# A sixth mask table, a third pair's weights split elsewhere, and VectorE's order in two kinds of turns (graph attention and a ternary feed-forward layer, one core)

## The chip, the cores and the metric

The kernel runs on one core of one Trainium2 chip. The metric is the device time in microseconds, lower is better. The median of three runs stands for it.

## What is computed

384 nodes with 1024 features go through one graph attention layer and one feed-forward layer with ternary weights, each with a layer norm before it and a residual sum behind it.

```python
x = x + gnn(layernorm(x), edges, edge_type, edge_type_weights, ...)
x = x + ffn(layernorm(x), W1, b1, W2, b2)

# gnn: N = 384, H = 16 heads of 64
q, k, v = x @ wq.T + bq, x @ wk.T + bk, x @ wv.T + bv
q2, k2, v2 = q @ wiq.T + biq, k @ wik.T + bik, v @ wiv.T + biv     # split into heads
mask = full((N, N), -inf); mask[src, dst] = softplus(edge_type_weights)[edge_type - 1]
mask[diagonal] = where(isneginf(diagonal), w[3], diagonal)
out = softmax(q2 @ k2.T / 8 + mask) @ v2                            # per head
return out @ wo.T + bo

# ffn: quantize(W) = clip(round(W / (mean(|W|) + 1e-5)), -1, 1)
return relu(x @ quantize(W1).T + b1) @ quantize(W2).T + b2
```

There are 12672 edges. Several can name the same cell of the mask; the last of them wins.

## The kernel before

**Precision.** A matrix product in the attention part takes three passes: every operand is split into a high part (w_hi, a rounded copy) and a low part (w_lo, the value less the high part), and high x high, high x low and low x high are summed. So every slab of weights (128 x 1024, 512 KB) that SyncE loads into one of three slots of `raw` is first copied (w_hi) and then subtracted (w_lo). In the first projections ScalarE copies and VectorE subtracts. GpSimd does both for later pairs.

**The mask.** The 12672 edges are 99 chunks of 128 (`CH`). VectorE finds which edge wins its cell (compare, in blocks of nine chunks, with keys that SyncE broadcasts into `probs`), and GpSimd writes chunk after chunk with an indirect DMA into tables in HBM of 384 x 384 values (line 451). Chunk c goes to table `TABLE_OF[c]`, round robin over `TABLES` = 5, and waits until the last chunk of the same table has landed. Later chunks win over earlier ones within one table, and tables of later chunks win over the others. Table 0 starts from the diagonal and minus infinity (`first_table`), the others from zeros. SyncE reads each table back when all its chunks have landed: first the 128 rows of part 0 of every table (line 358), then the other two parts of each table in one DMA (line 360). Table 0 goes to `mask_n`, the others into halves of `hT_hi` and `hT_lo`, which are free then. `make_mask(n)` lays the tables of part n over `mask_n[:, n]` with one predicated copy for each table from 1 on, on VectorE (line 897).

**The turns.** The second projections (queries and keys) and the attention go by pairs of heads: PAIRS = 8, in TURNS = 11 turns of `stage2(i)`. In turn i TensorE projects pair i in six pieces, scores pair p = i - 2 in three pieces of two tiles, transposes ("turns") the softmax rows of p, and multiplies by the values for f = i - 3. From turn 8 on the projections' places hold parts of the output projection. Each engine has an order written out by hand, all in order:

- TensorE: projection piece 0, score 0, piece 1, turn tiles 4 and 5 of f, score 1, piece 2, values of f, turn tiles 0 and 1 of p, piece 3, score 2, pieces 4 and 5, turn tiles 2 and 3 of p. Score 1 waits until VectorE has masked the first two tiles (score_max), score 2 for the next two; a tile is turned when it is `normed`.
- VectorE (`mask_scores` adds the mask and takes the row's maximum, `norm` divides by the sum): the order of the diff below. In turn 1 it makes mask part 0 after the query's bias, and part 1 at the end; part 2 stands before the fifth tile of pair 0 (turn 2).
- ScalarE: exponentials (`exp`), the high parts of projections (`project_out`) and turned tiles, and between them the absolute values and sums (`magnitudes`, line 555) of the feed-forward weights that SyncE streams into four buffers. In turn 2 one stream stands before the third exponential.
- GpSimd: after its last scatter it splits pair i + 1's two slabs for i = 1 to 7 (`split_slot`, lines 460 and 462: a copy and a subtraction each), and the output projection's slab in slot 1 behind the first two. Pairs 0 and 1 are split by ScalarE and VectorE.
- SyncE: in its turn 2 it issues the table reads, and behind them the slabs of pair 3 and the streams of turn 2.

After the turns come the residual, the second layer norm and the feed-forward part, 32 steps of ternary products that TensorE runs without a gap.

Of the kernel before, what the change touches and what calls it, by code (L numbers as in the profile page):

```python
# [44 lines left out]
TABLES = 5  # L45
# [15 lines left out]
WO_FIRST = 3  # L61
# [27 lines left out]
def gnn_ffn_kernel(nc, x, edge_rows, edge_cols, edge_w, w_slabs, biases, bo, ffn_slabs, b1, b2, out):  # L89
# [3 lines left out]
    with ctx:  # L93
# [90 lines left out]
        def table_part(t, n):  # L184

            return (mask_n, *table_sb)[t][:, n]
# [35 lines left out]
        rest_in = sem("rest_in")  # L222
# [25 lines left out]
        def w2_ready(eng, i, j):  # L248

            if i < 2:  # L250
                eng.wait_ge(w_lo_made, STAGE2 + 2 * i + j + 1)
            else:
                eng.wait_ge(pool_lo, 2 * i + j - 2 - (i == 2))

        @block.sync
        def _(sp):
# [86 lines left out]
            for i in range(1, PAIRS + 1):  # L343
                for j in range(2):
                    fetch_pair(i, j)
                    if i <= PAIRS:
                        for _ in range((G_PAIRS[i - 1] + 1 - j) // 2):
                            fetch_gamma(next(gammas))
                if i == 2:

                    sp.wait_ge(slab_done, STAGE1)
                    def table_dram(t, n, till):

                        return tables[t][n * P * N:till * P * N].rearrange("(n p m) o -> p n (m o)", n=till - n, p=P)

                    for t in range(TABLES):
                        sp.wait_ge(scattered[t], 16 * SIZES[t])
                        sp.dma_start(table_part(t, 0), table_dram(t, 0, 1)[:, 0]).then_inc(table_in[t], 16)
                    for t in range(TABLES):
                        sp.dma_start((mask_n, *table_sb)[t][:, 1:NT], table_dram(t, 1, NT)).then_inc(rest_in, 16)  # L360
            for k in range(3, KO):

                slot = WO_IN_SLOT[k % 3]
                if k < 6:
                    sp.wait_ge(pool_lo, (WO_FIRST, 2 * PAIRS - 2, 2 * PAIRS - 1)[k - 3])
# [29 lines left out]
        def _(pool):  # L395
# [74 lines left out]
            for i in range(1, PAIRS):  # L470
# [4 lines left out]
                if i == 1:  # L475
                    split_slot(1, KO + 4, STAGE2)

            for k in WO_BY_POOL:
                pool.wait_ge(w_hi_made, STAGE2 + 4 + k - 2)
# [17 lines left out]
        def _(eng):  # L497
# [93 lines left out]
            def split_pair(j):  # L591

                slot = (2, 0)[j]
                eng.wait_ge(raw_in[slot], 16 * (KO + 4 + j))
                eng.wait_ge(slab_done, STAGE2 + 1 + j)
# [39 lines left out]
            def stage2(i):  # L635
# [30 lines left out]
                if i == 0:  # L666
                    split_pair(0)
# [12 lines left out]
                if i == 0:  # L680
                    split_pair(1)
# [45 lines left out]
        def _(dve):  # L727
# [161 lines left out]
            def make_mask(n):  # L889
                if n == 0:  # L890
                    dve.wait_ge(table_in[0], 16)
                else:
                    dve.wait_ge(rest_in, 16 * TABLES)
# [9 lines left out]
            def mask_scores(p, k):  # L903

                if 0 <= p < PAIRS:
                    if p == 0:
                        if k == 4:
                            make_mask(2)
# [47 lines left out]
            def split_pair(j):  # L956

                slot = (2, 0)[j]
                dve.wait_ge(w_hi_made, STAGE2 + 3 + j)
# [36 lines left out]
            def stage2(i):  # L996
# [22 lines left out]
                if i == 0:  # L1019
                    split_pair(0)  # L1020
# [4 lines left out]
                if i == PAIRS:  # L1025
                    dve.wait_ge(w_hi_made, STAGE2 + 4 + 3)
                    v.tensor_tensor(wo_lo[:, 2], raw[:, WO_IN_SLOT[2]], wo_hi[:, 2].bitcast(F32),
                                    ALU.subtract).then_inc(wo_lo_made[2], 1)
# [6 lines left out]
                norm(p, 2)  # L1035
                norm(p, 3)
                project_out(i, 1)
                if i == 0:
                    split_pair(1)
                if i == LAG - 1:  # L1040
                    make_mask(1)
# [75 lines left out]
        def _(pe):  # L1117
# [68 lines left out]
            def out_part(y, kos):  # L1186
# [12 lines left out]
                for ko in kos:  # L1199
                    pe.wait_ge(pv_lo, ko + 1)  # L1200
                    if ko < 3:
                        pe.wait_ge(pool_lo, (WO_FIRST, 2 * PAIRS - 2, 2 * PAIRS - 1)[ko])
# [231 lines left out]
```

## Time and profile before

| | us |
|---|---|
| median of 3 runs (513.69 to 515.68) | 513.78 |
| the profiled execution | 516.0 |
| its span, first to last instruction | 514.3 |
| TensorE busy | 472.5 |
| VectorE busy | 347.3 |
| ScalarE busy | 318.2 |
| GpSimd busy | 199.7 |
| feed-forward loops, about 340 to 514 | 174 |

The span is the time between the first and the last instruction of the profiled execution; its own time is measured around it. Busy times of engines overlap. An engine that is idle costs nothing unless TensorE or the end waits for it. PEclk in the profile is the share of TensorE's full clock that was granted: 1.00 is 2.4 GHz, 0.50 is 1.2 GHz.

### The profile page before, as it was taken

How to read it: one execution, taken by the hardware profiler on the slowest of the kernel's cores; microseconds unless marked ns; L12 is line 12 of the kernel's file. 1: busy time of each engine (PE TensorE's matmuls, PEld its weight loads, DVE VectorE, ACT ScalarE, POOL GpSimd, SP SyncE). 2: the span in 40 equal slices, each digit the busy share in tenths (PEclk: the TensorE clock that was granted, in tenths of full speed). 3: DMA queues.
4: the chain of work that ended last, by engine and by line, in shares of the span. 5: the costliest groups of instructions: out<-in, count | busy, mean ns of one | idle time of the engine just before them, and what ended most of it. 6: DMA issues, size and time to landing. Idle time of an engine off the chain costs nothing.

```text
span 514.3 us, 8164 instructions
## 1 busy us (share of the span) xinstructions
PE 472.5 (92%) x2611; PEld 364.1 (71%) x2611; DVE 347.3 (68%) x804; ACT 318.2 (62%) x547; POOL 199.7 (39%) x170
## 2 busy tenths in 40 slices
PE   0999999999999568999999799889999999999992
PEld 0999999998889457899888487765555555555550
DVE  4997677666534678787877877877576656565642
ACT  7545878776665046789887455165656565656551
POOL 4678877777776934464457300001011000000001
PEclk9999999999999779999999899999999999999997
DMA  7996999999984745537563702116766675666513
GB/s 278 347 389 245 400 397 378 353 342 381 334 309 130 247 196 195 186 144 245 189 227 118 245 2 83 41 42 206 235 191 215 181 224 180 212 193 213 191 41 122
DMA packets 37732, 113.75 MB, mean 221 GB/s; under 512 B 7174, under 2 KB 11340, under 8 KB 37708
## 3 DMA queue, kind: packets, MB, share of 16 engines
q1 hardware_dynamic: 34540, 113.41, 63.2%
q0 software_dynamic: 3168, 0.06, 0.4%
q8 instruction: 11, 0.18, 0.1%
q14 instruction: 13, 0.11, 0.1%
HBM read 108.82 MB, written 4.62 MB: 221 GB/s over the span
## 4 chain that ended last, share of the span: by engine, by line
PE 54%; DMA 21%; issue 7%; POOL 7%; DVE 6%; ACT 3%; SPq 1%; POOLq 0%; DVEq 0%; ACTq 0%
DMA mask_table<-value,cell 17%; PE bank L1336 16%; PE bank L1369 16%; POOL mask_table L451 6%; PE bank L1132 5%; PE bank L1134 4%; PE bank L1133 4%; PE bank L1278 3%; PE bank L1250 3%; PE bank L1261 3%; DMA mask_table<-zeros 1%; DMA hT_lo<-mask_table 1%; DMA rows_i<-in_edge_rows 1%; DVE mask_n L897 1%; DVE pT_lo L929 1%
## 5 line engine op out<-in xcount | busy, mean ns | idle before, releaser
L451 POOL DMA_INDIRECT mask_table<-value,cell x99 | 110.9, 1120 | 37.3 <-issue 22.1
L984 DVE SCALAR_TENSOR_TENSOR tern<-stream,thr,sgn 128x1024 f16<-128x1024 f32 x64 | 79.5, 1281 | 20.2 <-PE bank L1369 18.4
L1336 PE MATMUL bank<-h_hi,tern 128*128 128x384 f16 (+2 forms) x272 | 83.6, 317 | 2.6 <-DVE h_lo L1066 2.6
L1336 PE MATMUL bank<-h_lo,tern 128*128 128x384 f16 (+2 forms) x272 | 83.6, 317 | 0.0
L555 ACT ACTIVATE stream<-stream 128x1024 f32<-128x1024 f32 x64 | 67.6, 1058 | 18.1 <-DMA stream<-in_ffn_slabs 17.5
L582 ACT ACTIVATE sgn<-stream,thr 128x1024 f16<-128x1024 f32 x64 | 69.8, 1134 | 2.4 <-DVE thr L974 2.4
L1134 PE MATMUL bank<-hT_hi,w_lo 128*128 128x384 f32 x184 | 61.5, 334 | 0.0
L1132 PE MATMUL bank<-hT_hi,w_hi 128*128 128x384 f32 x184 | 61.5, 334 | 0.0
L1133 PE MATMUL bank<-hT_lo,w_hi 128*128 128x384 f32 x184 | 61.5, 334 | 0.0
L1369 PE MATMUL bank<-tern,act_hi 128*128 128x512 f16 x192 | 57.3, 379 | 1.1 <-DVE act_lo L1097 1.1
L706 ACT ACTIVATE act<-bank,b1s,hs 128x384 f32<-128x384 f32 x32 | 21.5, 671 | 58.1 <-PE bank L1336 58.1
L1369 PE MATMUL bank<-tern,act_lo 128*128 128x512 f16 x192 | 57.3, 379 | 0.0
L602 ACT ACTIVATE probs<-probs,sm 128x384 f32<-128x384 f32 x48 | 29.2, 609 | 44.7 <-DVE sm L911 44.1
L783 DVE TENSOR_TENSOR w_lo<-raw,w_hi 128x1024 fp32r<-128x1024 f32 x33 | 40.4, 1223 | 19.0 <-ACT w_hi L539 19.0
L1132 PE MATMUL bank<-qkv_hi,w_hi 128*128 128x384 f32 x128 | 47.8, 374 | 5.5 <-POOL w_lo L462 5.5
L1097 DVE TENSOR_TENSOR act_lo<-act,act_hi 128x384 f16<-128x384 f32 x32 | 23.2, 725 | 43.4 <-ACT act_hi L710 43.4
L487 POOL TENSOR_TENSOR xs<-xs,b2r 128x1024 f32<-128x1024 f32 x3 | 7.1, 2358 | 98.3 <-ACT act L706 98.3
L1133 PE MATMUL bank<-qkv_lo,w_hi 128*128 128x384 f32 x128 | 44.5, 347 | 0.0
L1134 PE MATMUL bank<-qkv_hi,w_lo 128*128 128x384 f32 x128 | 44.3, 346 | 0.0
L492 POOL TENSOR_TENSOR xs<-xs,raw 128x512 f32<-128x512 f32 x2 | 2.5, 1270 | 104.7 <-ACT raw L722 104.7
L539 ACT ACTIVATE w_hi<-raw 128x1024 fp32r<-128x1024 f32 x34 | 35.9, 1056 | 11.2 <-PE bank L1134 6.1
L1336 PEld LDWEIGHTS bank<-h_hi,tern 128*128 128x128 f16 x272 | 26.6, 98 | 20.4 <-DVE h_lo L1066 3.0
(185 smaller groups left out, 1008.9 us busy)
## 6 DMA issues: line engine op xcount, KB each, us to landing
stream<-in_ffn_slabs SPq DMA_DIRECT2D x128, 512.0 KB, 4.5
raw<-in_w_slabs SPq DMA_DIRECT2D x56, 512.0 KB, 5.2
probs<-key_scratch SPq DMA_DIRECT2D x11, 576.0 KB, 7.2
mask_table<-zeros SPq DMA_DIRECT2D x4, 576.0 KB, 7.1
mask_table<-value,cell POOLq DMA_INDIRECT x99, 5.6
xs<-in_x SPq DMA_DIRECT2D x3, 512.0 KB, 5.0
out<-xs SPq DMA_DIRECT2D x6, 256.0 KB, 2.2
hT_hi<-mask_table SPq DMA_DIRECT2D x2, 384.0 KB, 4.5
```

The lines of the kernel that those rows point to most:

```text
L451: g.indirect_dma_start(out=tables[t], out_offset=bass.IndirectOffsetOnAxis(ap=cell[:, c:c + 1], axis=0), in_=value[:, c:c + 1], in_offset= ...
L539: a.activation(w_hi[:, s % 3], raw[:, s % 3], ACT.Copy).then_inc(w_hi_made, 1)
L555: a.activation(stream[:, g % 4], stream[:, g % 4], ACT.Abs, accum_out=gacc[:, g:g + 1]).then_inc(gamma_done, 1)
L582: a.activation(sgn[:, m, u], stream[:, 2 * m + u], ACT.Sign, bias=thr[:, m:m + 1]).then_inc(sgn_made, 1)
L602: a.activation(probs[:, k], probs[:, k], ACT.Exp, bias=sm[:, 0, k:k + 1], scale=-1.0, accum_out=sm[:, 2, k:k + 1]).then_inc(exped, 1)
L783: v.tensor_tensor(w_lo[:, s % 3], raw[:, s % 3], w_hi[:, s % 3].bitcast(F32), ALU.subtract).then_inc(w_lo_made, 1)
L984: v.scalar_tensor_tensor(out=tern[:, m, u], in0=stream[:, 2 * m + u], scalar=thr[:, m:m + 1], in1=sgn[:, m, u], op0=ALU.is_gt, op1=ALU.min ...
L1132: t_.matmul(outp, l_hi, r_hi, start=first, stop=False)
L1133: t_.matmul(outp, l_hi, r_lo, start=False, stop=False)
L1134: return t_.matmul(outp, l_lo, r_hi, start=False, stop=last)
L1336: ins = t_.matmul(bank[BANK_HID + u][:, at], tern[:, 0, u, ko * P:(ko + 1) * P], h[:, ko, at], start=(ko == 0 and part == 0), stop=(ko == ...
L1369: ins = t_.matmul(bank[BANK_Y + 2 * n + c][:], (act_hi, act_lo)[part][:, u, n * P:(n + 1) * P], tern[:, 1, u, c * 512:(c + 1) * 512], star ...
```

## The change

- `TABLES` is 6. The sixth table is read back into `probs[:, 3:6]`, which the keys leave and the fourth to sixth score tiles use later; SyncE waits for the last comparison before it (keys_used). Each part n of each table is now a DMA of its own: six for part 0, six for part 1, six for part 2, and each part has its own semaphore.
- ScalarE and VectorE split the third pair's slabs too (BY_POOL = 3). GpSimd splits the output slab in slot 1 right after the scatters, then the pairs from the fourth on.
- VectorE makes mask part 1 in turn 2 before the third score tile, where it was at the end of turn 1. In turn 2 it normalises tiles 0 and 1 before that mask, not behind score tiles 2 and 3.
- In turns 8 and later VectorE normalises tiles 2 and 3 right behind tiles 0 and 1, ahead of the value sums. In turn 8 the subtraction of an output slab (`wo_lo[:, 2]`) moves from before the turned tiles to behind the scores.

```diff
-TABLES = 5
+TABLES = 6
+BY_POOL = 3
-WO_FIRST = 3
+WO_FIRST = 1
+WO_SECOND = 2 * (PAIRS - BY_POOL) + 2
...
-            return (mask_n, *table_sb)[t][:, n]
+            return (mask_n, *table_sb, probs[:, NT:])[t][:, n]
...
-            if i < 2:
+            if i < BY_POOL:
                 eng.wait_ge(w_lo_made, STAGE2 + 2 * i + j + 1)
             else:
-                eng.wait_ge(pool_lo, 2 * i + j - 2 - (i == 2))
+                eng.wait_ge(pool_lo, 2 * (i - BY_POOL) + j + 2)
...
+                    sp.wait_ge(keys_used, BLOCKS)
                     for t in range(TABLES):
                         sp.wait_ge(scattered[t], 16 * SIZES[t])
                         sp.dma_start(table_part(t, 0), table_dram(t, 0, 1)[:, 0]).then_inc(table_in[t], 16)
-                    for t in range(TABLES):
-                        sp.dma_start((mask_n, *table_sb)[t][:, 1:NT], table_dram(t, 1, NT)).then_inc(rest_in, 16)
+                    for n in range(1, NT):
+                        for t in range(TABLES):
+                            sp.dma_start(table_part(t, n), table_dram(t, n, n + 1)[:, 0]).then_inc(rest_in[n - 1], 16)
...
-            for i in range(1, PAIRS):
+            split_slot(1, KO + 4, STAGE2)
+            for i in range(BY_POOL - 1, PAIRS):
                 split_slot(2, KO + 4 + i, STAGE2 + 2 * i + 1)
                 if i > LAG:
                     pv_low(i - LAG - 1)
                 split_slot(0, KO + 5 + i, STAGE2 + 2 * i + 2)
-                if i == 1:
-                    split_slot(1, KO + 4, STAGE2)
...
-                        if k == 4:
-                            make_mask(2)
+                        if k in (2, 4):
+                            make_mask(k // 2)
...
@@ VectorE, stage2(i) @@
+                if p == 0:
+                    norm(p, 0)
+                    norm(p, 1)
                 mask_scores(p, 2)
                 mask_scores(p, 3)
-                norm(p, 0)
-                norm(p, 1)
+                if p > 0:
+                    norm(p, 0)
+                    norm(p, 1)
+                if i >= PAIRS:
+                    norm(p, 2)
+                    norm(p, 3)
                 project_out(i, 0)
-                if i == 0:
-                    split_pair(0)
+                if i < BY_POOL - 1:
+                    split_pair(i, 0)
                 if i == LAG - 1:
                     make_mask(0)
                 pv_sum(f, 0)
                 pv_sum(f, 1)
-                if i == PAIRS:
-                    dve.wait_ge(w_hi_made, STAGE2 + 4 + 3)
-                    v.tensor_tensor(wo_lo[:, 2], ...).then_inc(wo_lo_made[2], 1)
                 turn(p, 0)
                 turn(p, 1)
                 mask_scores(p, 4)
                 mask_scores(p, 5)
                 if f >= PAIRS - 1 - LAG:
                     pv_low(f)
-                norm(p, 2)
-                norm(p, 3)
+                if i < PAIRS:
+                    norm(p, 2)
+                    norm(p, 3)
+                if i == PAIRS:
+                    dve.wait_ge(w_hi_made, STAGE2 + 2 * BY_POOL + 3)
+                    v.tensor_tensor(wo_lo[:, 2], ...).then_inc(wo_lo_made[2], 1)
                 project_out(i, 1)
-                if i == 0:
-                    split_pair(1)
-                if i == LAG - 1:
-                    make_mask(1)
+                if i < BY_POOL - 1:
+                    split_pair(i, 1)
```

ScalarE's `split_pair(i, j)` gets the same loop bound (turns 0 and 1).

## Rows read from the trace of the kernel before

**Rows 1.** The page: the span, and the scatters' group (busy us, mean ns, idle before).

```profile
span 514.3 us, 8164 instructions
...
L451 POOL DMA_INDIRECT mask_table<-value,cell x99 | 110.9, 1120 | 37.3 <-issue 22.1
```

**Rows 2.** Stretches: busy us of each engine, then granted clock, DMA share, GB/s.

```profile
168.00:173.00 5.00, 0.00 (x0) 0.00 (x0) 3.33 (x2) 0.52 (x1) 4.61 (x4) 0.94 0.48 127
173.00:179.00 6.00, 5.62 (x19) 4.78 (x20) 5.05 (x4) 0.00 (x0) 5.84 (x5) 0.50 0.98 326
...
180.00:184.00 4.00, 0.29 (x2) 0.00 (x0) 3.29 (x7) 0.27 (x1) 0.93 (x1) 0.83 1.03 421
184.00:189.00 5.00, 4.78 (x19) 3.84 (x20) 3.19 (x14) 4.45 (x12) 1.04 (x1) 0.50 0.34 138
...
292.00:295.00 3.00, 3.00 (x10) 2.06 (x10) 2.48 (x9) 0.09 (x1) 1.30 (x1) 0.50 0.14 56
```

**Rows 3.** Waits from 168 to 200 us: us in total, times, longest.

```profile
PE bank L1132 <- POOL w_lo L462: 5.5, 1, 5.5
...
PE bank L1250 <- DVE sm L911: 3.9, 1, 3.9
```

**Rows 4.** The timeline of GpSimd: start us, us, line, [idle before].

```profile
22.96 1.30 POOL L451 DMA_INDIRECT mask_table<-value,cell  x1 [1.61 <-issue]
...
120.87 1.04 POOL L451 DMA_INDIRECT mask_table<-value,cell  x1 [1.25 <-DMA mask_table<-value,cell]
...
168.59 0.97 POOL L451 DMA_INDIRECT mask_table<-value,cell  x1 [0.30 <-issue]
169.54 1.07 POOL L460 CAST w_hi<-raw 128x1024 fp32r<-128x1024 f32 x1
170.70 2.54 POOL L462 TENSOR_TENSOR w_lo<-raw,w_hi 128x1024 fp32r<-128x1024 f32 x1
```

**Rows 5.** Line 451 (min/median/max) and its landing; and the chain's row before 120.87.

```profile
L451 POOL DMA_INDIRECT mask_table<-value,cell x99: 969/972/1977, 23.0 to 168.6; - x99
...
DMA to landing us min/median/max: 2.1/5.6/7.2
...
113.08 7.02 DMA mask_table<-value,cell
```

**Rows 6.** The timeline of VectorE around the masks.

```profile
161.10 1.23 DVE L960 TENSOR_TENSOR w_lo<-raw,w_hi 128x1024 fp32r<-128x1024 f32 x1 [0.33 <-ACT w_hi L596]
...
171.10 2.58 DVE L897 COPY_PREDICATED mask_n<-hT_hi 128x384 f32<-128x384 int32 x1
...
182.03 1.21 DVE L897 COPY_PREDICATED mask_n<-hT_lo 128x384 f32<-128x384 int32 x2
...
190.20 2.30 DVE L897 COPY_PREDICATED mask_n<-hT_hi 128x384 f32<-128x384 int32 x2
...
194.96 0.61 DVE L920 TENSOR_SCALAR_CACHE_REDUCE probs<-probs,sm 128x384 f32<-128x384 f32 x1
```

**Rows 7.** Table reads, time to landing: line 358 (part 0), then line 360.

```profile
DMA to landing us min/median/max: 2.3/2.4/2.6
...
DMA to landing us min/median/max: 3.0/5.0/6.5
```

**Rows 8.** The timeline of SyncE's queue: the first read of line 360.

```profile
172.05 0.43 SPq L360 DMA_DIRECT2D mask_n<-mask_table  x1
```

**Rows 9.** The timeline of ScalarE: the fifth slab's copy, and a stream.

```profile
28.83 1.06 ACT L539 ACTIVATE w_hi<-raw 128x1024 fp32r<-128x1024 f32 x1 [2.31 <-DMA raw<-in_w_slabs]
...
184.94 1.04 ACT L555 ACTIVATE stream<-stream 128x1024 f32<-128x1024 f32 x1
```

**Rows 10.** The timeline of TensorE at the end of turn 8.

```profile
290.29 0.55 PE L1261 MATMUL bank<-ident,probs 128*128 128x128 f32 x3 [3.58 <-DVE probs L920]
```

**Rows 11.** The timeline of VectorE in the same turn.

```profile
285.32 1.71 DVE L1027 TENSOR_TENSOR wo_lo<-raw,wo_hi 128x1024 fp32r<-128x1024 f32 x1
...
290.88 1.28 DVE L994 TENSOR_TENSOR xs<-xs,bank 128x512 f32<-128x512 f32 x2
```

More of the change, by code:

```diff
@@ L221, in gnn_ffn_kernel @@
         table_in = [sem(f"table_in{t}") for t in range(TABLES)]
-        rest_in = sem("rest_in")
+        rest_in = [sem(f"rest_in{n}") for n in range(1, NT)]
         mask_made = [sem(f"mask_made{n}") for n in range(NT)]
@@ L364, in _ @@
                 if k < 6:
-                    sp.wait_ge(pool_lo, (WO_FIRST, 2 * PAIRS - 2, 2 * PAIRS - 1)[k - 3])
+                    sp.wait_ge(pool_lo, (WO_FIRST, WO_SECOND, WO_SECOND + 1)[k - 3])
                 else:
@@ L589, in split_out, with split_pair @@
                 a.activation(wo_hi[:, k - 3], raw[:, slot], ACT.Copy).then_inc(w_hi_made, 1)
-            def split_pair(j):
+            def split_pair(i, j):
                 slot = (2, 0)[j]
-                eng.wait_ge(raw_in[slot], 16 * (KO + 4 + j))
-                eng.wait_ge(slab_done, STAGE2 + 1 + j)
+                eng.wait_ge(raw_in[slot], 16 * (KO + 4 + i + j))
+                eng.wait_ge(slab_done, STAGE2 + 2 * i + 1 + j)
                 a.activation(w_hi[:, slot], raw[:, slot], ACT.Copy).then_inc(w_hi_made, 1)
@@ L892, in make_mask @@
                 else:
-                    dve.wait_ge(rest_in, 16 * TABLES)
+                    dve.wait_ge(rest_in[n - 1], 16 * TABLES)
                 for t in range(1, TABLES):
@@ L954, in project_out, with split_pair @@
                            bias[:, 3 + j, i:i + 1]).then_inc(proj_lo_made, 1)
-            def split_pair(j):
+            def split_pair(i, j):
                 slot = (2, 0)[j]
-                dve.wait_ge(w_hi_made, STAGE2 + 3 + j)
+                dve.wait_ge(w_hi_made, STAGE2 + 2 * i + 3 + j)
                 v.tensor_tensor(w_lo[:, slot], raw[:, slot], w_hi[:, slot].bitcast(F32),
@@ L1034, in stage2 @@
                     pv_low(f)
-                norm(p, 2)
-                norm(p, 3)
+                if i < PAIRS:
[3 more added lines that the diff above has]
+                    dve.wait_ge(w_hi_made, STAGE2 + 2 * BY_POOL + 3)
+                    v.tensor_tensor(wo_lo[:, 2], raw[:, WO_IN_SLOT[2]], wo_hi[:, 2].bitcast(F32),
+                                    ALU.subtract).then_inc(wo_lo_made[2], 1)
                 project_out(i, 1)
-                if i == 0:
-                    split_pair(1)
-                if i == LAG - 1:
-                    make_mask(1)
+                if i < BY_POOL - 1:
+                    split_pair(i, 1)
                 if i == PAIRS:
@@ L1201, in out_part @@
                     if ko < 3:
-                        pe.wait_ge(pool_lo, (WO_FIRST, 2 * PAIRS - 2, 2 * PAIRS - 1)[ko])
+                        pe.wait_ge(pool_lo, (WO_FIRST, WO_SECOND, WO_SECOND + 1)[ko])
                     else:
```

8 lines of the change are left out of this document (3 added, 5 removed).

## The prediction

> **What bounds the kernel now.** I read the page first: TensorE is busy for 472 of 514 us, so time can come from its idle time and from its clock, and the last 174 us (the feed-forward part) run without a gap. The slices put the idle time before 16 us, around 168 to 196 us and around 287 us. The change touches the last two places.
>
> The waits and the stretches tell the first place [rows 2, 3]. TensorE stands still from 167.9 to 173.4 us until GpSimd, which has been scattering edges until then, has split the third pair's weights (5.5 us). It stands again from 180.3 to 184.2 us, for the first masked scores (3.9 us). The granted clock is at half (1.2 GHz) in 173 to 179 and in 184 to 189 us, behind each of these stops; at half clock 5 to 6 us of work cost 2.5 to 3 us extra. The second place is the end of turn 8 (i = 8): TensorE waits 3.58 us for the normalised rows of the third and fourth score tile, and works at half clock from 292 to 295 us [rows 2, 10].
>
> What releases the first place is the end of the scatters: 99 of them, first at 22.96, last at 168.59 us, 1.486 us apart [rows 4]. Unhindered, one takes 0.97 us and 0.30 us of issue. Durations above 0.97 sum to 110.9 - 99 x 0.97 = 14.9 us, idle time above 0.30 to 37.3 - 29.7 = 7.6 us [rows 1]. Only the idle part is a wait for the table (like the 1.25 us before 120.87); 1.3 us of it stand before the very first. The median duration is 0.972 us and single ones reach 1.98 [rows 5]: no table is waited for inside a duration, so a table more doesn't help there.
>
> **Part 1, the sixth table.** A table comes round every 5 x 1.27 = 6.4 us today and every 7.6 us afterwards. A scatter lands 5.6 us (median) and at most 7.2 us after its start [rows 5], and the next one of that table starts about 0.8 us behind (landed at 120.1, started at 120.87 [rows 4, 5]). The sixth table therefore takes away 7.6 - 1.3 = 6.3 us nearly whole; I take 6.0. Bounds: 0 (if landings get slower with six in flight) and 6.3. The last scatter starts at 162.6, GpSimd is free at 163.6, and it lands after about 3.1 to 3.5 us, near 166.
>
> It costs a zero table of 576 KB more at the start. Today the fifth weight slab is waited for by ScalarE (2.31 us, until 28.83 [rows 9]); from there 1.06 us for the copy and 1.2 for the subtraction, while TensorE needs the slab only when the fourth projection ends, about 34.3 us, so some 2 us are spare. 576 KB at 421 GB/s [rows 2] are 1.4 us: hidden. If the cover were gone it is at most 1.4 us.
>
> The tables are read in twelve pieces of 192 KB behind the first part, where five of 384 KB were. The five, issued 172.05 to 174.06, landed from 3.0 to 6.5 us after issue [rows 7, 8]: 5.5 us for four steps, 1.38 us each, so 0.69 for 192 KB. After: the last first part lands near 168.8 (2.4 us behind its issue [rows 7]), the second part of all six near 173, the third part near 177. Queued behind them on SyncE are the fourth pair's first slab (near 178.5), the magnitudes' stream of this turn (near 179.8) and the pair's second slab (near 182.5). So the stream, on time today, is late: ScalarE has it ahead of the third exponential, and 1.04 us of work with it [rows 9].
>
> Three more predicated copies cost 3 x 0.6 = 1.8 us of VectorE when nothing interferes (two took 1.21 us from 182.03) [rows 6].
>
> **Part 2, the third pair's weights.** ScalarE and VectorE have them ready about when the second pair is through, so TensorE's wait of 5.5 us goes. It costs ScalarE 2 x 1.06 (idle there) and VectorE 2 x 1.23 us [rows 6]: the second one stands in the chain below. GpSimd still splits the output slab first, right after its scatters (1.07 + 2.54 us [rows 4]).
>
> What sets the price of the mask is on whom the copies fall. A copy that takes 0.6 us took 2.58 us at 171.10, and ended only with GpSimd's subtraction (170.70 to 173.24); the first of the two from 190.20 did the same, while the normalisation at 194.96, with one SBUF tensor input, kept its 0.61 us beside a working GpSimd [rows 4, 6]. So a copy, once behind a running GpSimd tensor instruction, waits for its end. The Trainium skill (SBUF — State Buffer, on the shared port pair) states this as a rule: a VectorE instruction with two SBUF inputs and a GpSimd one that reads SBUF lock each other out for whole instructions. The trace agrees, with 2.58 against 0.6 us. By this rule the third mask below takes 5.3 us; by the free copies alone it would take 3.1 us and the forecast would be 507.0.
>
> **Part 3, VectorE's chain in the mask's turn.** TensorE's order is unchanged; it waits for VectorE at three places (first score_max, third score_max, normalised tiles 2 and 3). Step by step, from rows: VectorE's first split (due at 165.5) is held by GpSimd's of the output slab (163.6 to 167) until 168.0; five copies x 0.62 end the first mask at 171.1; key bias 0.6, second split 1.23; two masked scores 1.05, at 174.0; their exponentials and norms, now ahead of the second mask, 1.9, at 175.9; five copies, 179.0; two scores, 180.05. TensorE has waited some 2 and 1.4 us by then. ScalarE's late stream puts the exponentials to 181.0 and VectorE's query bias to 183.7 and its two turned parts to 184.6. The third mask starts there, GpSimd's split of the fourth pair's second slab at 183.6, as TensorE has finished the pair: five copies cost 3.1 + 2.2 = 5.3 us, to 189.9. Two scores 1.05, two norms 1.55: 192.5, and the last turned tile ends near 193.1 us. Today it ends at 196.9: 3.8 us gained.
>
> But TensorE has had nothing since 183.5, over 8 us. Stops of 5.5 and 3.9 us each brought the clock to half [rows 2, 3]; this one should too, and the 5.3 us at half clock after it (as 184 to 189 today) cost 2.6 us, now in the turns 196 to 270 that TensorE bounds. Net gain of parts 1 to 3: 3.8 - 2.6 = 1.2 us. Bounds: +7 (no collision, stream on time, 191 us or less, little clock lost) and -3.5 (both later masks fully behind GpSimd, 4.7 us more).
>
> **Part 4, the last turns.** Today VectorE does the value sums, the 1.71 us subtraction of an output slab, turned parts, scores and pv_low before the two norms, which end at 290.9, when the early sums begin [rows 11]. Their exponentials were ready by 281.7. After, the norms end at 283.6 in idle time, TensorE goes on at 286.7 with the two tiles and stops at 287.7 for early_sums; ahead of that on VectorE stand turned parts, scores, pv_low (to 287.9) and the moved subtraction (1.22 with GpSimd idle): the first sum is done at 289.8. Today that work starts at 291.6: 1.8 us. A stop of 2 us is shorter than any that halved the clock, so 3.2 us at half clock (1.6 us) go too [rows 2]. Sum 3.4 us; bounds 1.8 (clock falls anyway) and 4.9 (nothing in between). The norms of turn 9 move within VectorE's slack: nothing.
>
> **Sum.** 514.3 - 1.2 - 3.4 = 509.7 us of span. The profiled execution took 516.0 us as a whole, the median of the runs is 513.78; I subtract the 4.6 from the median: 509.2 us, 0.9% less. About 0.5%, 2.6 us, is what a measurement can tell from no change, so the border is 511.2.
>
> **Rivals.**
> - The copies miss GpSimd's splits, the stream lands before the third exponentials, the clock stays or falls when it doesn't matter. For it: the slabs land only near 178.5 and 182.5, so a microsecond decides. Parts 1 to 3 give 5 to 7 us, the time is 503 to 505. Against: the second split starts just where the third mask does.
> - The sixth table does nothing, because landings slow down with traffic (they reach 7.2 us when the DMA engines are full). Scatters end at 169.6, only one split of GpSimd's now stands beside the first mask (it ends near 175), and the chain behind it reaches 197. With the clock -2.8, with part 4 +3.4: 513.2, no change.
> - Slower: the lock decides. 15 copies stand where 12 did; if GpSimd's split of the output slab holds the first mask and the two of the fourth pair hold the other masks whole (about 3.4 us each, 10.3 in all, of which 3.5 are in my sum), the chain is 6.8 us longer: -5.6 + 3.4, 516.0 us. It turns to a loss from 4.6 us of extra hold. For it: today's first mask took 7.9 us for four copies. Against: only two later splits fall there and each lets one copy through.
> - No loss by the clock. Stops of 3.6 to 5.5 us here were each followed by half clock; if the long one before tiles 2 and 3 isn't, the sum is 2.6 us better, 506.6, and counts with the first rival.
>
> **Chances.** My forecast (507 to 511.2) 0.48; first rival 0.25; table without effect or gain eaten, within 0.5%, 0.21; slower by over 0.5% (above 516.3, the lock and more) 0.06. Range 503.5 to 513.5: it leaves out the slower cases and the best end of the first rival. Faster 0.73, same 0.21, slower 0.06.
>
> **What would show it.** Right: last scatter near 162.6 us, no idle over 0.30 between scatters; no TensorE wait for GpSimd's w_lo; a stop of 6 to 8 us before tiles 2 and 3 of the first pair, then half clock; copies of 1.5 to 2.6 us in the third mask; no 3.6 us wait at the end of turn 8 and full clock behind it. Wrong: scatters still 1.48 us apart; a TensorE stall near 30 us in the first projections; masks without long copies (too pessimistic), or TensorE waiting for the fourth pair's weights, split later than now.

## The result, and the profile after

The changed kernel takes 512.21 us (median of 16 runs), the kernel before 515.18 us in the same session (16 runs): a ratio of 0.9944, interval 0.9927 to 0.9962, so 0.56% or 2.9 us faster (2.0 to 3.8). The profiled spans say 514.3 and 510.7 us, 3.6 us less. The forecast was 4.6 us less. One profile is one execution: the 16 runs of the changed kernel lie between 509.76 and 513.66 us, so a profile tells where time goes, and the medians what a change is worth.

The page of the changed kernel: span and scatters, which answer to [rows 1].

```profile
span 510.7 us, 8177 instructions
...
L455 POOL DMA_INDIRECT mask_table<-value,cell x99 | 109.4, 1105 | 32.2 <-issue 25.2
```

TensorE's waits from 168 to 200 us [rows 3]. The wait for GpSimd's `w_lo` is gone; one long stop has come in its place.

```profile
PE bank L1270 <- DVE probs L923: 6.8, 1, 6.8
PE bank L1259 <- DVE sm L914: 2.7, 2, 1.9
```

Stretches of the changed kernel (engines, then granted clock, DMA share, GB/s, as [rows 2]). The clock is at half in most of 176 to 180, of 193 to 198 and of 289 to 293 us.

```profile
176.00:180.00 4.00, 4.00 (x20) 3.66 (x17) 3.80 (x10) 0.39 (x2) 0.49 (x1) 0.57 1.05 415
180.00:186.00 6.00, 5.09 (x29) 4.19 (x28) 4.50 (x10) 4.60 (x11) 3.21 (x2) 1.00 0.85 315
186.00:193.00 7.00, 0.33 (x2) 0.33 (x3) 6.79 (x13) 1.56 (x5) 3.66 (x2) 0.80 0.69 261
193.00:198.00 5.00, 5.00 (x22) 4.08 (x21) 3.34 (x12) 2.00 (x5) 0.00 (x0) 0.60 0.15 59
...
290.00:293.00 3.00, 3.00 (x12) 2.25 (x12) 2.01 (x9) 1.05 (x3) 0.08 (x1) 0.56 0.27 105
```

GpSimd's timeline [rows 4]: the last scatter starts at 161.66 us, the split of the output slab follows. The last two rows are the split of the fourth pair's second slab.

```profile
161.66 0.97 POOL L455 DMA_INDIRECT mask_table<-value,cell  x1 [0.30 <-issue]
162.63 1.06 POOL L464 CAST w_hi<-raw 128x1024 fp32r<-128x1024 f32 x1
163.77 3.27 POOL L466 TENSOR_TENSOR w_lo<-raw,w_hi 128x1024 fp32r<-128x1024 f32 x1
...
186.01 1.13 POOL L464 CAST w_hi<-raw 128x1024 fp32r<-128x1024 f32 x1 [2.71 <-PE bank L1143]
187.22 2.53 POOL L466 TENSOR_TENSOR w_lo<-raw,w_hi 128x1024 fp32r<-128x1024 f32 x1
```

VectorE's timeline [rows 6]: a split of a weight slab, the first mask (its first copy waited for a table read), the second, the third.

```profile
162.78 2.00 DVE L963 TENSOR_TENSOR w_lo<-raw,w_hi 128x1024 fp32r<-128x1024 f32 x1 [0.33 <-ACT w_hi L599]
...
169.82 1.24 DVE L900 COPY_PREDICATED mask_n<-hT_hi 128x384 f32<-128x384 int32 x2 [1.64 <-DMA hT_hi<-mask_table]
...
177.29 1.22 DVE L900 COPY_PREDICATED mask_n<-hT_hi 128x384 f32<-128x384 int32 x2
...
185.06 1.21 DVE L900 COPY_PREDICATED mask_n<-hT_hi 128x384 f32<-128x384 int32 x2
186.30 3.88 DVE L900 COPY_PREDICATED mask_n<-hT_lo 128x384 f32<-128x384 int32 x2
190.22 0.58 DVE L900 COPY_PREDICATED mask_n<-probs 128x384 f32<-128x384 int32 x1
```

To see where the span changed, I set each of TensorE's 2611 matmuls against the same matmul of the kernel before and subtract their start times. The difference (negative: earlier now) is 0 to 54 us, +1.46 at 56 us (+1.7 by 160 us), -2.97 at the first transposition of tiles 2 and 3 (192.67 us), -1.32 once the half clock behind it is over, unchanged up to 285 us, and -3.60 from 294 us to the end. Hence: **the start-up loses 1.5 us, the mask's turn gains 2.8 net of its clock, the last turns gain 2.3.** (TensorE stands at 192.67 us where it stood at 195.64.)

The start-up. ScalarE's timeline of the changed kernel: the fifth slab [rows 9] comes 2.7 us later, and a stream is worked on at 51.20 us that was at 49.51 us before; then TensorE's waits from 20 to 160 us (there were none before).

```profile
31.57 1.06 ACT L542 ACTIVATE w_hi<-raw 128x1024 fp32r<-128x1024 f32 x1 [5.36 <-DMA raw<-in_w_slabs]
...
51.20 1.06 ACT L558 ACTIVATE stream<-stream 128x1024 f32<-128x1024 f32 x1 [5.28 <-DMA stream<-in_ffn_slabs]
```

```profile
PE bank L1141 <- DVE w_lo L786: 1.3, 1, 1.3
```

The last turns: TensorE's timeline at the end of turn 8 [rows 10]. The 3.58 us wait is gone, another of 2.19 us for the first early sum follows.

```profile
285.06 0.82 PE L1270 MATMUL bank<-ident,probs 128*128 128x128 f32 x6
288.07 0.50 PE L1141 MATMUL bank<-w_hi,hT_hi 128*128 128x512 f32 x1 [2.19 <-DVE xs L997]
```

VectorE there [rows 11]: the sum stands right behind the moved subtraction.

```profile
286.20 1.22 DVE L1046 TENSOR_TENSOR wo_lo<-raw,wo_hi 128x1024 fp32r<-128x1024 f32 x1
287.33 1.28 DVE L997 TENSOR_TENSOR xs<-xs,bank 128x512 f32<-128x512 f32 x2
```

### The profile page after: what moved, and what is told of

It is laid out like the page before. It is cut to its first block, busy times and chain, and to the rows that moved or that the text cites. A ratio compares the mean times of both kernels' runs of the same rounds, so it can differ in the third digit from the quotient of the medians.

```text
span 510.7 us, 8177 instructions
## 1 busy us (share of the span) xinstructions
PE 471.0 (92%) x2611; PEld 363.8 (71%) x2611; DVE 347.6 (68%) x809; ACT 319.1 (62%) x549; POOL 191.9 (38%) x166
## 4 chain that ended last, share of the span: by engine, by line
PE 79%; DVE 8%; DMA 5%; ACT 3%; SPq 2%; issue 1%; POOL 0%; POOLq 0%; DVEq 0%; ACTq 0%
PE bank L1345 16%; PE bank L1378 16%; PE bank L1141 13%; PE bank L1143 12%; PE bank L1142 12%; DMA stream<-in_ffn_slabs 4%; PE bank L1287 3%; PE bank L1259 3%; PE bank L1270 3%; DVE w_lo L786 1%; DVE mask_n L900 1%; SPq L364 1%; DMA xs<-in_x 1%; DVE probs L799 1%; ACT w_hi L542 1%
## 5 line engine op out<-in xcount | busy, mean ns | idle before, releaser
L455 POOL DMA_INDIRECT mask_table<-value,cell x99 | 109.4, 1105 | 32.2 <-issue 25.2
```

What stands on the lines that cost most here:

```text
L455: g.indirect_dma_start(out=tables[t], out_offset=bass.IndirectOffsetOnAxis(ap=cell[:, c:c + 1], axis=0), in_=value[:, c:c + 1], in_offset= ...
```

## The experiments

All ratios are to the kernel before. Where a later time is compared with the changed kernel's, I take the difference of the two ratios times 515 us; such differences are good to about 2 us. The spans are those of single executions, which differ from each other by 2 us and more where the clock falls in one and not in another. So places and mechanisms are read from the traces, and a gain in the time counts only as far as the ratios bear it out.

**1. The sixth table's zeros issued behind the fifth slab.**

```
-                        for c in range(3, TABLES):
+                        for c in range(3, TABLES - 1):
                             set_table(TABLE_OF[c])
                         fetch_keys(1)
+                    if i == 0 and j == 1:
+                        set_table(TABLE_OF[TABLES - 1])
```

> The changed kernel, but SyncE issues the sixth table's zeros one weight slab later, behind the fifth slab. Theory A (the sixth table's zeros make TensorE late in the first projections, through VectorE's third sum with the output bias, SyncE's wait for it and the slabs behind that wait): the fifth slab lands about 1.4 us or more earlier, the wait of 1.3 us near 54 us goes, and TensorE's work before the mask is as early as in the kernel before: 1.0 to 1.5 us less than the changed kernel. Rival B (the 1.3 us come from elsewhere, scatters or streams): no change, the wait near 54 us stays.

Ratio 0.9953 (0.9928 to 0.9977), span 510.8 us. ScalarE's timeline: the fifth slab is back in time, and the sixth takes the delay over.

```profile
29.06 1.07 ACT L544 ACTIVATE w_hi<-raw 128x1024 fp32r<-128x1024 f32 x1 [2.83 <-DMA raw<-in_w_slabs]
...
32.99 1.06 ACT L544 ACTIVATE w_hi<-raw 128x1024 fp32r<-128x1024 f32 x1 [2.40 <-DMA raw<-in_w_slabs]
```

TensorE still waits 1.5 us for `w_lo`. Theory A falls as it was put: moved behind the fifth slab, the 576 KB delay the sixth, and TensorE is as late.

**2. The early sums ahead of the output slab's subtraction** (turn 8).

```
                 if i == PAIRS:
+                    early_sums()
                     dve.wait_ge(w_hi_made, STAGE2 + 2 * BY_POOL + 3)
                     v.tensor_tensor(wo_lo[:, 2], ...)
...
-                if i == PAIRS:
-                    early_sums()
```

> The changed kernel, but in turn 8 VectorE does the early sums before the subtraction of the output slab. Theory A (what stops TensorE there for 2.2 us is the subtraction ahead of the first early sum): the stop is 1.0 us and ends 1.2 us earlier; if the clock then keeps its level, 0.7 us more: 1.2 to 1.9 us less. Rival B (another wait, of turned tiles or of the clock at half whatever the stop): 0 to 0.7 us less, or the loss comes back where the subtracted slab is needed.

Ratio 0.9905 (0.987 to 0.994), span 508.8 us, matmuls from 294 us on 1.84 us earlier than in the changed kernel. The stop, and the stretch (TensorE alone) that was at 0.56:

```profile
PE bank L1140 <- DVE xs L997: 1.1, 1, 1.1
...
290.00:293.00 3.00, 2.59 (x18) 1.00 0.44 172
```

Theory A holds: at the first early sum TensorE is 0.9 us ahead (the stop is 1.1 us shorter), and the full clock behind it gives the other 1.0.

**3. GpSimd holds its split of the fourth pair's second slab until the third mask is made.**

```
+                if i == BY_POOL - 1:
+                    pool.wait_ge(mask_made[2], 1)
                 split_slot(0, KO + 5 + i, STAGE2 + 2 * i + 2)
```

> The changed kernel, but GpSimd splits the fourth pair's second slab only when the third mask part is made. Theory A (the predicated copies of the third mask wait behind GpSimd's instructions): its five copies take 3.0 us where they took 5.7, TensorE's stop of 6.8 us before the third and fourth tile becomes 4.2 us, the clock falls all the same, and 2.3 to 2.8 us are gained. Rival B (the slab is then late for turn 3, or the long copies are DMA traffic into mask tables): under 0.5 us, with a TensorE wait for w_lo in turn 3, or copies as long as before.

Ratio 0.9892 (0.9851 to 0.9932), span 508.3 us, 2.4 us earlier from the third mask on (2.7 by the times). VectorE's timeline, the third mask:

```profile
185.31 1.21 DVE L902 COPY_PREDICATED mask_n<-hT_hi 128x384 f32<-128x384 int32 x2
186.55 1.20 DVE L902 COPY_PREDICATED mask_n<-hT_lo 128x384 f32<-128x384 int32 x2
187.79 0.58 DVE L902 COPY_PREDICATED mask_n<-probs 128x384 f32<-128x384 int32 x1
```

The pair of copies that took 3.88 us takes 1.20 when GpSimd is idle. By the Trainium skill (SBUF — State Buffer, Who interferes with whom) a VectorE instruction with two SBUF inputs and a GpSimd one that reads SBUF shut each other out; the experiment agrees, with 2.7 us for one GpSimd split.

**4. VectorE's old order in the last turns** (norms of tiles 2 and 3 behind the scores, subtraction ahead of the turned parts).

```
-                if i >= PAIRS:
-                    norm(p, 2)
-                    norm(p, 3)
                 project_out(i, 0)
...
+                if i == PAIRS:
+                    (the subtraction of wo_lo[:, 2])
                 turn(p, 0)
...
-                if i < PAIRS:
-                    norm(p, 2)
-                    norm(p, 3)
-                if i == PAIRS:
-                    (the subtraction of wo_lo[:, 2])
+                norm(p, 2)
+                norm(p, 3)
```

> The changed kernel with VectorE's old order in the last turns (norms of the third and fourth tile behind the scores, the subtraction ahead of the turned tiles). Theory A (part 4 of the change was worth the shift that the traces show, because the clock falls anyway): 2.3 us more than the changed kernel. Rival B (as forecast, 3.4 us, the clock kept): 3.4 us more. Both expect the wait of 3.6 us for the normalised tiles at the end of turn 8 back.

Ratio 0.9994 (0.9968 to 1.002), span 512.3 us. TensorE's waits from 280 to 300 us:

```profile
PE bank L1266 <- DVE probs L923: 3.8, 2, 3.6
```

In the last turns 1.9 us are lost, nearer theory A.

**5. Five tables again, all else changed** (`TABLES = 5`).

> The changed kernel with five tables again, all else kept (thirds of the tables read one by one, third pair split by ScalarE and VectorE, both new orders of VectorE). Theory A (the sixth table is worth its 6 us of scatters, and it alone costs the start-up): the scatters are again 1.47 to 1.49 us apart and end near 168.5 us instead of 162.6; in the first projections VectorE's third sum with bo ends near 46.1 us as in the kernel before, and TensorE's 240th matmul comes 1.4 us earlier than with six tables; the first pair's last tile is turned later by 6 us of scatters less 1.4 us of start-up less what waits are absorbed: 1 to 4 us later, and the whole takes 1 to 3 us more than the changed kernel. Theory B (five tables would do, since the third pair no longer waits for GpSimd and the masks wait for other things): the start-up's 1.4 us are gained and nothing is lost, 1.0 to 1.5 us less than the changed kernel.

Ratio 0.9958 (0.9935 to 0.9981), span 513.5 us: 2.8 us more by the profiles, 0.7 by the times. The profiled execution was the slowest of its twelve (515.24 us, median 512.97), so the 2.8 overstate it; what the sixth table is worth as a whole isn't clear of noise. TensorE is 1.7 us earlier at 56 us, so the start-up's loss belongs to the sixth table. At tiles 2 and 3 it is 2.7 us later in this execution. GpSimd and VectorE, timelines of this run:

```profile
168.77 0.98 POOL L455 DMA_INDIRECT mask_table<-value,cell  x1 [0.30 <-issue]
...
170.89 2.55 POOL L466 TENSOR_TENSOR w_lo<-raw,w_hi 128x1024 fp32r<-128x1024 f32 x1
```

```profile
169.55 1.72 DVE L900 COPY_PREDICATED mask_n<-hT_hi 128x384 f32<-128x384 int32 x1 [3.20 <-DMA hT_hi<-mask_table]
171.69 2.20 DVE L900 COPY_PREDICATED mask_n<-hT_hi 128x384 f32<-128x384 int32 x1 [0.42 <-DMA hT_hi<-mask_table]
173.92 1.21 DVE L900 COPY_PREDICATED mask_n<-hT_lo 128x384 f32<-128x384 int32 x2
```

The scatters end 7.1 us later (168.77 against 161.66), but the first mask only 2.2 (175.1 against 172.9). So something other than the scatters sets the first mask with six tables: experiments 9 and 10.

**6. The third pair's weights split by GpSimd** (`BY_POOL = 2`).

> The changed kernel with the third pair's two slabs split by GpSimd again behind its scatters, six tables and all orders kept. Theory A (the early end of the scatters does most of the work, the hand-over of the pair little): GpSimd is free at 162.6 us, splits the output slab to about 166 and the pair's slabs to about 169 and 172; TensorE stops 1 to 3 us for them, VectorE is spared 2.45 us, but GpSimd's two splits stand beside the first mask's copies and hold it. The first pair's last tile is turned 0 to 2 us later, the whole takes 0 to 2 us more. Theory B (the hand-over is worth the stop of 5.5 us that it takes away): TensorE stops over 3 us for the pair, its clock falls to half there, and the whole takes over 2.5 us more.

Ratio 0.9975 (0.9951 to 1.0), span 513.0 us, of which 0.96 us is a later first matmul. By the times 1.6 us more. Theory A, by another way: TensorE never waits for GpSimd's weights. Instead the first mask ends at 177.5 us, 4.5 later. Of these, 1.9 stand before its first copy (1.0 is the late start): the table reads go out at 167.44 us instead of 165.26, behind a slab fetch that waits for a split on VectorE of 3.20 us. The rest is GpSimd's split of the pair's second slab (171.69 to 175.8 us), which holds the copies. VectorE's timeline:

```profile
171.68 1.91 DVE L900 COPY_PREDICATED mask_n<-hT_hi 128x384 f32<-128x384 int32 x2 [4.07 <-DMA hT_hi<-mask_table]
173.63 3.24 DVE L900 COPY_PREDICATED mask_n<-hT_lo 128x384 f32<-128x384 int32 x2
```

**7. The third sum with `bo` at the head of VectorE's turn.**

```
             for s in range(1, STAGE1):
+                if s == BO_AT[2]:
+                    v.tensor_tensor(xs[:, 2], xs[:, 2], bor, ALU.add).then_inc(bo_added, 1)
                 low_q(s - 1)
...
-                if s in BO_AT:
+                if s in BO_AT[:2]:
```

> The changed kernel with VectorE's third sum of the input and bo at the head of its turn (about 43.9 to 45.1 us) instead of at its end (46.55 to 47.77 us). SyncE waits for this sum before it fetches the next weight stream, and ScalarE waits for that stream ahead of its next split. Theory A (the late fifth slab makes VectorE late, and the delay is handed on only through this sum): the streams are fetched near 45.1 instead of 47.8 us, ScalarE goes on near 48.5 instead of 51.2 us, the start-up loss of 1.3 to 1.5 us at TensorE's 240th matmul is gone (0.3 us or less against the kernel before, perhaps a gain), and the whole takes 1.0 to 1.5 us less than the changed kernel. Theory B (slabs and DMA engines are late by themselves, since 576 KB more have to be moved): TensorE is still 1 us or more late at that matmul, and the time doesn't change by over 0.5 us. Theory C (the start-up is repaired, but the tables are ready no sooner, as the scatters set the mask's time): late matmul repaired, the gain lost again at 170 to 190 us.

Ratio 0.9911 (0.9875 to 0.9947), span 509.4 us. SyncE's, then ScalarE's timeline of this run: the streams go out at 45.26 instead of 47.79 us, and ScalarE goes on 2.65 us earlier.

```profile
45.26 0.80 SPq L299 DMA_DIRECT2D stream<-in_ffn_slabs  x2
```

```profile
48.55 1.07 ACT L558 ACTIVATE stream<-stream 128x1024 f32<-128x1024 f32 x1 [1.69 <-DMA stream<-in_ffn_slabs]
```

TensorE has no wait from 20 to 160 us; its matmul of 56.33 us starts at 55.40, and the span is 1.3 us shorter (1.7 by the times). Theory A holds. The delay was handed on by a queue: VectorE, late by the slab, made the sum late, SyncE fetches streams only behind it, and ScalarE has a stream ahead of its next split.

**8. The three edits together** (2, 3 and 7).

> The changed kernel with three edits together: the third sum with bo early, GpSimd holding its split of the fourth pair's second slab until the third mask is made, and the early sums ahead of the output slab's subtraction in turn 8. Theory A (three separate losses that add up): the sum of what each gives alone, 1.0 to 1.5 and 2.4 and 1.8 us, 5.2 to 5.7 us less than the changed kernel, span near 505.3 us. Theory B (the start-up's gain is lost at the mask, whose start is set by the scatters, or TensorE waits for the withheld slab): 3.5 to 4.3 us less, span near 506.7 us.

Ratio 0.9834 (0.9799 to 0.9868), span 505.8 us: 4.9 us less than the changed kernel (5.7 by the times), between the theories. Part of the start-up's gain is lost at the first mask. The last scatter starts at 158.53 us here, 3.1 us sooner than in the changed kernel, yet the first mask starts at 169.67 us: GpSimd's split of the output slab (160.15 to 163.70 us) now meets the split on VectorE that SyncE waits for (161.60 to 164.79, 3.19 us instead of 1.23). That last scatter landed at 162.9 us, not at 161.44 as my next expectation has it.

**9. Reads of the tables' first parts ahead of SyncE's fetch of the third pair's second slab**, on top of 8.

```
             for i in range(1, PAIRS + 1):
                 for j in range(2):
+                    if (i, j) == (2, 1):
+                        (the waits and the six reads of part 0)
                     fetch_pair(i, j)
...
                 if i == 2:
-                    (the waits and the six reads of part 0)
```

> The three edits together, and SyncE's reads of the tables' first parts ahead of its fetch of the third pair's second slab instead of behind it. In the run with the three edits the scatters had landed by 161.44 us, but the reads started at 165.28 us, because that fetch waits for VectorE's split of another slab, which GpSimd held (161.60 to 164.79 us); the first mask started at 169.67 us, 2.66 us after VectorE was free. Theory A (the queue order on SyncE, not the scatters, sets the first mask here): the reads go out by 162 us, the first mask starts near 167.1 us, the whole is 1.5 to 2.7 us shorter than with the three edits. Theory B (the reads were not what TensorE waits for in the end: the third mask or the late slab set the turn's end): mask earlier, the last tile turned less than 0.7 us earlier, and no change of the time over 0.5 us.

Ratio 0.9804 (0.9763 to 0.9845), span 502.4 us, 3.4 less than experiment 8 (1.5 by the times). SyncE's and VectorE's timelines:

```profile
160.15 0.34 SPq L356 DMA_DIRECT2D mask_n<-mask_table  x1
...
165.06 0.32 SPq L356 DMA_DIRECT2D probs<-mask_table  x1
```

```profile
166.11 1.23 DVE L967 TENSOR_TENSOR w_lo<-raw,w_hi 128x1024 fp32r<-128x1024 f32 x1 [0.33 <-ACT w_hi L601]
167.25 1.23 DVE L904 COPY_PREDICATED mask_n<-hT_hi 128x384 f32<-128x384 int32 x2
```

Theory A: the first mask starts 2.4 us earlier, with no wait, the turning of tiles 2 and 3 starts 2.0 us earlier, and behind a stop of 2.7 instead of 4.2 us the clock stays full, which gives the other 1.4.

**10. That edit alone on the changed kernel.**

> The changed kernel with that edit alone (first parts of the tables read ahead of the fetch of the third pair's second slab). Theory A: the first reads go out near 161 us, the last when the last scatter has landed, near 165.8 us, so the last first part lands near 168.3 us instead of 171.7, the first mask starts at 168.2 us behind VectorE's split instead of at 169.8, and the last tile is turned 1 to 1.6 us earlier: 1.0 to 1.6 us less than the changed kernel. Theory B (the slab that is now behind costs as much, being fetched at 166.3 instead of 164.8 us, or the copies run into GpSimd's split, which lasts to 167.0 us): within 0.5 us of the changed kernel.

Ratio 0.9901 (0.9866 to 0.9937), span 509.7 us. In the mask's turn nothing is gained (0.4 us later at 198 us, as at the start), which is theory B: VectorE's split now meets GpSimd's. (GpSimd is late in this execution: the last scatter starts at 163.40 us, not at 161.66.)

```profile
167.38 2.56 DVE L963 TENSOR_TENSOR w_lo<-raw,w_hi 128x1024 fp32r<-128x1024 f32 x1 [0.33 <-ACT w_hi L599]
169.87 0.58 DVE L900 COPY_PREDICATED mask_n<-hT_hi 128x384 f32<-128x384 int32 x1
```

The span's 1.0 us comes from 290 to 293 us, where nothing was edited. TensorE's stop before the first early sum is the same (2.22 us), but the clock stays full behind it, where the changed kernel had 0.56:

```profile
290.00:293.00 3.00, 3.00 (x19) 2.24 (x18) 2.38 (x11) 0.99 (x3) 0.59 (x1) 1.00 0.48 193
```

So the 1.0 us isn't the edit's. The times say 2.2 us; that has no cause in the trace, and I leave it open.

**11. The first pair's norms of tiles 0 and 1 behind the second mask again.**

```
-                if p == 0:
-                    norm(p, 0)
-                    norm(p, 1)
                 mask_scores(p, 2)
                 mask_scores(p, 3)
-                if p > 0:
-                    norm(p, 0)
-                    norm(p, 1)
+                norm(p, 0)
+                norm(p, 1)
```

> The changed kernel with the first pair's normalisations of its first two tiles behind the second mask and its scores again, as before the change. Theory A (TensorE is fed earlier by the new order, but the third mask ends the turn either way): TensorE waits some 3 us more for the first normalised tiles near 178 us and is later with the next scores; the turned parts come later on VectorE, so the third mask starts 0 to 2 us later and the whole takes 0.5 to 2 us more. Theory B (the order makes no difference, since VectorE's work is the same and the stop of TensorE before the third and fourth tiles swallows it): within 0.5 us.

Ratio 0.9895 (0.985 to 0.994), span 508.3 us: 2.3 us **less** (2.5 by the times, just at the edge of what they can tell), which neither theory had. TensorE's waits from 168 to 200 us, and two stretches:

```profile
PE bank L1266 <- DVE probs L923: 4.0, 3, 2.0
PE bank L1255 <- DVE sm L914: 2.5, 1, 2.5
```

```profile
177.00:187.00 10.00, 8.19 (x30) 6.57 (x29) 6.16 (x18) 4.52 (x12) 3.41 (x2) 0.50 0.92 355
...
193.00:198.00 5.00, 5.00 (x34) 4.29 (x34) 3.89 (x13) 2.20 (x6) 0.51 (x1) 1.00 0.56 210
```

TensorE is slower from 177 to 187 us, where it would have to wait for VectorE anyway. It is through with the third pair later, so GpSimd's split starts at 190.02 us, behind the third mask, whose five copies take 3.1 us instead of 5.7. The last stop is 2.0 us and the clock stays full behind it. At 192 us TensorE is 0.8 us ahead, behind the stretch 2.3. So 1.5 of the 2.3 us hang on the clock behind a stop of 2.0 us, a length that went either way in these runs; that a repetition would keep them isn't shown.

**12. The same on top of 9.**

> The version with all four edits (third sum with bo early, GpSimd holding its split, early sums ahead of the subtraction, tables' first parts read ahead of the third pair's second slab) and, besides, the first pair's normalisations of tiles 0 and 1 behind the second mask again. Alone, this last edit took 2.3 us from the changed kernel's span: TensorE's stop of 6.8 us became four short ones, the clock was full behind the last, and GpSimd's split came after the third mask. Theory A (that gain is the same one that the held split and the clock give in the version with four edits): span within 0.7 us of that version's 502.4 us. Theory B (it comes on top, by shorter stops of TensorE): 1 to 2 us less. Theory C (with the masks earlier, holding the first tiles back delays TensorE's own work and the half clock falls where it counts): 1 to 2 us more.

Ratio 0.9784 (0.9754 to 0.9813), 504.38 us (before 515.33), span 502.5 us. Theory A: once GpSimd's split is held, this order gives nothing more. This version and that of experiment 9, whose intervals overlap, are 2% faster than the kernel before.

## Why the prediction was right or wrong

The sign was right, the size too large: 4.6 us forecast, 3.6 by the profiles, 2.9 by the times. Two steps failed: the zero table taken as hidden, and the clock taken as kept in the last turns. Together they cost 2.6 us of the forecast; two terms that came out better than forecast, the mask's turn and its clock, gave back 1.6. By terms of the sum:

| term | forecast | measured |
|---|---|---|
| start-up, "hidden" | 0 | -1.5 |
| mask turn up to tiles 2 and 3 | 3.8 | 4.4 (3.0 with the start-up's loss) |
| half clock behind it | -2.6 | -1.65 |
| last turns | 3.4 | 2.3 |
| sum | 4.6 | 3.6 |

**Start-up: the first step that failed ("hidden").** I set 576 KB against 2 us of slack between VectorE's subtraction and TensorE's need of that one slab. The slab came 2.7 us later, where I had 1.4, and VectorE's subtraction of it 1.6 later. The slack still held: TensorE doesn't stall there. What I didn't follow is who else is queued behind the late slab: the delay went through VectorE's sums, SyncE's wait for the third of them and ScalarE's stream to TensorE at 56 us. Experiment 5 (without the table) and 7 (without that link) both remove TensorE's wait. My bound for the lost cover was 1.4 us, the measured loss 1.3 to 1.5.

**Scatters: right, and worth less than it seems.** The last started at 161.66 us (forecast 162.6), idle time fell from 37.3 to 32.2 us. But the first mask started at 169.8, not at 168.0: the reads of the first parts are queued on SyncE behind a slab fetch that waits for VectorE's split, which GpSimd's split lengthened from 1.23 to 2.00 us, and the last first part landed at 171.7 us, not 168.8. The reads also took up to 4.2 us to land, where I had 2.4. Without the start-up's delay, and without that queue (experiments 7 and 9), the scatters' gain comes through at the first mask. On the changed kernel alone it doesn't (experiment 10).

**Third pair and masks: right, but for what the hand-over does.** The wait of 5.5 us went; in experiment 6 it went without the hand-over, which thus isn't what removed it: what it does is keep GpSimd's split off the first mask. The third mask took 5.7 us (forecast 5.3) for the reason given, shown by experiment 3. TensorE's stops came as forecast: 1.9 and 0.8 us (forecast 2 and 1.4), then 6.8 (over 8), followed by half clock. The part that I counted as good, the norms ahead of the second mask, costs 0.8 us before the clock and 2.3 with it, by the profiles (experiment 11): it feeds TensorE early, which brings GpSimd's split into the third mask and gathers TensorE's waiting into one long stop.

**Clock behind the long stop: over-sized**, 1.65 us and not 2.6. I took 5.3 us at half clock; the stretch 193 to 198 us has a mean clock of 0.60, which is 4 us at half, and TensorE's starts come 1.65 us nearer to those before in it. That it was 4 and not 5.3 us is partly the luck of one execution: behind nearly the same stop it was 5.2 us in experiment 10 and 5.3 in experiment 4.

**Last turns: the second step that failed (the clock kept).** The stop was 2.19 us (forecast 2.1), and the clock fell behind it: 2.3 us measured, near the lower bound's case (1.8), where I had 3.4. Eight profiled executions have this stop, 2.19 to 2.22 us long, with the same instructions around it: the changed kernel and experiments 1, 3, 5, 6, 7, 10 and 11. In six the clock fell, in experiments 6 and 10 it stayed full, and those two gained 1.5 us more in the last turns than the changed kernel, the forecast's term whole. So the term was sound in the time of the stop and a matter of luck in the clock. With a stop of 1.1 us (experiments 2, 8, 9 and 12) it stayed full in all four. My argument rested on the shortest stop in one trace, 3.6 us, which says nothing of shorter ones.

**Rivals.** The slower one (locks eat the gain) didn't come: one split held two copies. The table's effect on the scatters is shown (6.9 us earlier, 7.1 late again in experiment 5); its effect on the whole time isn't (0.7 us by the times), so this rival is refuted only for the scatters. The first rival's condition, copies clear of GpSimd, is experiment 3, and gave 2.4 us.

## What to carry to other kernels

When a transfer is added to a full stretch of the DMA engines, its delay isn't hidden because its first user has slack; follow the late engine's next instructions to every semaphore that a queue waits for. Between two engines that lock each other out early work can do harm: feeding TensorE sooner called up GpSimd's split in the middle of VectorE's masks. And a read that is ready goes ahead, in the issuing queue, of a fetch that waits for something else: 2.0 us before the clock in experiment 9, though nothing in the mask's turn in experiment 10, where the next split on VectorE was held instead. Last, where a stop of TensorE is near 2 us, count the clock as open, and compare profiles only after looking at the clock behind each stop.

## What was unexpected of the hardware

Stops of about 2 us go either way for the clock. Stops of 1.90 and 2.19 us (changed kernel, ending at 175.6 and 288.1 us) were followed by half clock, as were one of 1.97 us in experiment 8 and one of 2.38 in 9. Stops of 2.25 and 2.35 us (experiment 3), 1.96 (11) and 2.70 (9) were not, nor was any of 1.2 us or less. The length of the stop alone doesn't decide; the clearest case is the stop of 2.2 us before the first early sum, in six of eight executions followed by half clock. Stretches of experiment 3 behind its stop of 2.25 us (TensorE alone) to be set against 176 to 180 of the changed kernel:

```profile
176.00:178.00 2.00, 2.00 (x14) 1.00 1.08 414
178.00:180.00 2.00, 2.00 (x15) 1.00 1.03 420
```

A scatter on GpSimd is lengthened by a VectorE subtraction or sum with two SBUF inputs (1.2 us) that is already running when it starts, and not by one that starts behind it. In the changed kernel 23 of the 99 scatters took over 1.1 us; each of them started beside one that was running, and ended 0.84 to 1.09 us behind its end. The 29 beside which one started later took 0.97 to 1.09 us. The scatter at 159.72 us is one of the 23: it took 1.63 us, while VectorE's split ran from 159.28 to 160.50:

```profile
159.72 1.63 POOL L455 DMA_INDIRECT mask_table<-value,cell  x1 [0.30 <-DMA mask_table<-value,cell]
```

By the Trainium skill (SBUF — State Buffer, Who interferes with whom) such a subtraction takes only the shared read interface, and the writing of descriptors, it infers, needs the write interface. The scatters do wait for the subtraction here. But they read their values and cell numbers from SBUF too, so that read may be what waits, and no run here tells the two apart.
